# Reordered drain queues, a second output bank, and a split last step in a gated attention and expert kernel

## The diff under test

The attention output's second half of the last two turns (i = 8, 9) goes to a bank of its own, and the transpose of x in turn 9 moves behind the products 5 of unit 0. In the drain the queues of VectorE, ScalarE and TensorE get another order; the second group's routing on ScalarE and its distances on VectorE move into unit 2. On GpSimd the reciprocal deviation for the second layer norm moves from behind a turn's weight block into the middle of it. In turns 2 and 5 VectorE's weight scaling moves behind the attention's statistics. At the start the first load of x moves ahead of two weight loads. The first four down tiles of the last step run in two passes, and the last tile is computed, added and stored in two halves of 256 columns.

```diff
         def ps_out(i, j):
-            return bank[3] if j == 0 or i >= NB else bank[2]
+            return bank[3] if j == 0 else ps_tr[1] if i >= NB else bank[2]
...
+            load_x(0)
             sp.dma_start(proj_raw[:, 0:2, :], ...)   # theta_w
             sp.dma_start(proj_raw[:, 2:4, :], ...)   # phi_w
-            load_x(0)
...
# GpSimd
-            def w_sums(n):
+            def w_sums(n, between=lambda: None):
...
                 nc.gpsimd.tensor_tensor(s[:, 2], a11, a21, ALU.subtract).then_inc(w_summed, 1)
+                between()
                 pool.wait_ge(w_summed, done + 1)
...
-                if has(2):
+                def deviation():
                     inverse_deviation_2(i - 2)
+
+                if i >= 2:
+                    (w_sums, w_low_blocks, w_low_sums)[(i - 2) % 3]((i - 2) // 3, deviation)
...
# ScalarE, drain
                 route_inhibition(0)
+                hid_of(9)
                 route_weights(0)
                 gate11(0)
-                hid_of(9)
+                normalised_2(9)
                 high11(0)
                 x_high_sums(5)
-                normalised_2(9)
...
                 high12(1)
-                route_inhibition(1)
-                route_weights(1)
...
                 first_products(q)
+                if q == 2:
+                    route_inhibition(1)
+                    route_weights(1)
...
# VectorE, turns
+                if has(1):
+                    statistics_h(i)
                 if i in (2, 5):
                     weights_scale((i - 2) // 3)
                     w_in_place((i - 2) // 3)
-                if has(1):
-                    statistics_h(i)
...
# VectorE, drain
                 attention_added(8)
+                z_first(9)
+                variance_h(9)
+                statistics_2(8)
+                z_second(9)
+                route_distances(0)
+                shift_2(9)
+                sum_w(0)
+                hidden11(0)
+                attention_added(9)
+                x_sums(5)
+                statistics_2(9)
                 weights_scale(2)
+                shift_2(10)
                 w_in_place(2)
-                variance_h(9)
-                z_first(9)
-                route_distances(0)
-                z_second(9)
-                hidden11(0)
-                x_sums(5)
-                statistics_2(8)
-                sum_w(0)
-                shift_2(9)
-                attention_added(9)
-                statistics_2(9)
-                x_sums(6)
-                shift_2(10)
                 read_logits(4)
                 sum_22(0)
                 sum_21(0)
+                x_sums(6)
                 hidden22(0)
                 sum_12(0)
                 hidden21(0)
                 hidden12(0)
+                sum_u2(1)
                 x_sums(7)
                 read_logits(5)
                 route_zone(0)
-                sum_u2(1)
                 hidden11(1)
                 sum_w(1)
                 read_logits(6)
+                sum_22(1)
                 route_top(M1)
-                sum_22(1)
                 read_logits(7)
                 sum_21(1)
                 hidden22(1)
+                sum_12(1)
                 route_top(M2)
-                sum_12(1)
                 hidden21(1)
-                weights_maximum(3)
                 route_fallback()
                 hidden12(1)
+                weights_maximum(3)
                 route_mix(0)
                 coefficients(0, (0,))
                 route_z_of(1)
-                route_distances(1)
...
                 sum_u2(q)
+                if q == 2:
+                    route_distances(1)
...
# TensorE, drain
                 products7(0)
                 attention_out(9, has_of(9))
-                transpose_x(9, has_of(9))
                 router(9)
                 products5(0)
+                pe.wait_ge(acc_added, NB * CT)
+                transpose_x(9, has_of(9))
                 products4(0)
...
                 products6(q)
+                down(s, i * 4)
+                down(s, i * 4 + 1)
                 if q == 2:
                     spread_maximum(n)
-                down(s, i * 4)
-                down(s, i * 4 + 1)
...
# TensorE, end
-            for t in range(8):
-                down(STEPS - 1, t)
+            last_downs()
...
+            def last_downs():
+                s, q = STEPS - 1, UNITS - 1
+                for t in range(4):
+                    down_banks(s, t)
+                    pe.wait_ge(hl_ready, (q - 1) * 4 + 3)
+                    down_rows(s, t, DOWN[:2], ps_down[t][:])
+                for t in range(4):
+                    pe.wait_ge(hl_ready, q * 4 + 1)
+                    down_rows(s, t, DOWN[2:3], ps_down[t][:])
+                    pe.wait_ge(hl_ready, q * 4 + 3)
+                    down_rows(s, t, DOWN[3:], ps_down[t][:]).then_inc(down_mm, 1)
+                for t in range(4, 7):
+                    down(s, t)
+                down_banks(s, 7)
+                down_rows(s, 7, DOWN, ps_down[3][:, 0:D // 2], slice(0, D // 2)).then_inc(down_mm, 1)
+                pe.wait_ge(combined, s * 8 + 5)
+                down_rows(s, 7, DOWN, ps_down[0][:, 0:D // 2], slice(D // 2, D)).then_inc(down_mm, 1)
```

More of the change, by code:

```diff
@@ L416, in _ @@
             for s in range(STEPS - GROUPS, STEPS):
-                for t in range(8):
+                for t in range(8 if s < STEPS - 1 else 7):
                     sp.wait_ge(combined, s * 8 + t + 1)
@@ L420, in _ @@
                     sp.dma_start(out_v[:, n, :], acc[:, n, :]).then_inc(stored, 16)
-            sp.wait_ge(stored, 16 * NT)
+            for half in range(2):
+                n, c = acc_tile(STEPS - 1, 7), slice(half * D // 2, (half + 1) * D // 2)
+                sp.wait_ge(combined, STEPS * 8 + half)
+                sp.dma_start(out_v[:, n, c], acc[:, n, c]).then_inc(stored, 16)
+            sp.wait_ge(stored, 16 * (NT + 1))
         @block.gpsimd
@@ L477, in w_sums, with w_low_blocks @@
                 nc.gpsimd.tensor_tensor(s[:, 3], a12, s[:, 1], ALU.subtract).then_inc(w_summed, 1)
-            def w_low_blocks(n):
+            def w_low_blocks(n, between=lambda: None):
                 e, w = n // 3, n % 3
@@ L484, in w_low_blocks, with w_low_sums @@
                     nc.gpsimd.tensor_tensor(l[:, W11 + k], raw[:, 2 * k:2 * k + 2, 0:256], h[:, W11 + k], ALU.subtract)
+                between()
                 pool.wait_ge(wh_blocks, e * 5 + w * 2 + 2)
                 nc.gpsimd.tensor_tensor(l[:, W22], raw[:, 2:4, 256:512], h[:, W22], ALU.subtract).then_inc(raw_free, 1)
-            def w_low_sums(n):
+            def w_low_sums(n, between=lambda: None):
                 e, w = n // 3, n % 3
@@ L491, in w_low_sums @@
                 for n in range(4):
+                    if n == 2:
+                        between()
                     last = nc.gpsimd.tensor_tensor(wfl[e % 2][w][:, WS1 + n], sums_view(e % 2, w)[:, n],
@@ L1340, in _ @@
             hidden12(UNITS - 1)
-            for t in range(8):
+            for t in range(7):
                 combine(STEPS - 1, t)
+            for half in range(2):
+                s, n, c = STEPS - 1, acc_tile(STEPS - 1, 7), slice(half * D // 2, (half + 1) * D // 2)
+                dve.wait_ge(down_mm, s * 8 + 8 + half)
+                nc.vector.scalar_tensor_tensor(acc[:, n, c], ps_down[3 * (1 - half)][:, 0:D // 2], coef[:, s // GROUPS, n:n + 1],
+                                               acc[:, n, c], ALU.mult, ALU.add).then_inc(combined, 1)
         @block.tensor
@@ L1418, in products3, with down_banks @@
                 product(q, 1, "p3", ps_u[q % 2], False, u_mm)
-            def down(s, t):
-                e, j, rows = s // GROUPS, t // GB, slice((t % GB) * P, (t % GB + 1) * P)
+            def down_banks(s, t):
+                e = s // GROUPS
                 if s % GROUPS == 0 and t == 0:
@@ L1427, in down, with down_rows @@
                     pe.wait_ge(w_scaling, 5 * n + 1)
-                pe.wait_ge(hl_ready, (2 * s + 1) * 4 + 3 + j)
-                for n, f in enumerate((0, 2, 1, 3)):
+            def down_rows(s, t, order, ps, cols=slice(0, D)):
+                e, j, rows = s // GROUPS, t // GB, slice((t % GB) * P, (t % GB + 1) * P)
+                for n, f in order:
                     o = slot(s, f // 2, f % 2, j)
                     a, b = slot_h[:, o, rows], slot_l[:, o, rows]
-                    nc.tensor.matmul(ps_down[t % 4][:], a, wdh[e % 2][:, f, :], start=(n == 0), stop=False)
-                    nc.tensor.matmul(ps_down[t % 4][:], a, wdl[e % 2][:, f, :], start=False, stop=False)
-                    last = nc.tensor.matmul(ps_down[t % 4][:], b, wdh[e % 2][:, f, :], start=False, stop=(n == 3))
@@ L1435, in down @@
-                last.then_inc(down_mm, 1)
+                    nc.tensor.matmul(ps, a, wdh[e % 2][:, f, cols], start=(n == 0), stop=False, skip_group_check=True)
```

(21 more changed lines are left out.)

## What the kernel has to compute

```python
def reference(x, ctx, g_xattn, g_ffn, ...):          # x, ctx: (8, 256, 512) f32
    x = x + tanh(g_xattn) * xattn(layernorm(x), ctx) # 8 batches
    return x + tanh(g_ffn) * ffn(layernorm(x))       # 2048 tokens, 8 experts

def xattn(a, c):
    p = softmax(theta(c)^T @ phi(a))                 # (512, 512) for each batch
    t = p @ g(a)                                     # -> (128, 512)
    h = relu((t - mean(t)) * rsqrt(var(t) + eps) * gamma + beta)
    return out_w @ h + out_b + c

def ffn(x):                                          # dense: every expert sees every token
    w = golden_weights(x @ Wr)                       # routing weights, (tokens, 8)
    h = silu(x @ Wg[e]) * (x @ Wu[e])                # 512 -> 512
    return sum_e w[:, e] * (h @ Wd[e])               # 512 -> 512
```

## Baseline

| | before |
|---|---|
| time, median of 3 runs | 1110.09 us (1109.16 to 1112.37) |
| the profiled execution | 1113.88 us, span 1111.9 us |
| TensorE matmul busy | 1076.5 us (97%) |
| VectorE busy | 646.9 us (58%) |
| GpSimd busy | 491.6 us (44%) |
| ScalarE busy | 427.7 us (38%) |
| mean granted TensorE clock | 0.992 |
| chain that ended last | PE 84%, DVE 8%, issue 3%, POOL 3%, ACT 2% |

### Its profile

How to read it: one execution, slowest core, us unless ns; L and a number is a source line. 1 busy time by engine, 2 the same in 40 slices (tenths; PEclk the granted TensorE clock), 3 DMA queues, 4 the chain that set the end, 5 groups by cost and what they waited for, 6 DMA issues and landing times.

```text
span 1111.9 us, 13633 instructions
## 1 busy us (share of the span) xinstructions
PE 1076.5 (97%) x5034; PEld 511.7 (46%) x5034; DVE 646.9 (58%) x1108; ACT 427.7 (38%) x636; POOL 491.6 (44%) x460
## 2 busy tenths in 40 slices
PE   7999997989999999999999999999999999999998
PEld 3556553434444444444444444444444444444443
DVE  3779767777645554556455545564555555554442
ACT  3577864444324432343243423432233323331220
POOL 3269984556316531554145522553166315631110
PEclk9999998999999999999999999999999999999998
DMA  5222100111101110011101110111011101100112
GB/s 175 72 76 76 35 23 1 39 39 38 39 1 39 31 45 1 3 36 42 35 1 38 39 38 1 39 38 38 1 38 38 39 1 38 38 1 1 39 38 76
DMA packets 22065, 39.68 MB, mean 36 GB/s; under 512 B 2672, under 2 KB 3312, under 8 KB 22000
## 3 DMA queue, kind: packets, MB, share of 16 engines
q1 hardware_dynamic: 20864, 38.29, 10.4%
q10 hardware_dynamic: 1136, 0.53, 0.2%
HBM read 34.62 MB, written 4.19 MB: 35 GB/s over the span
## 4 chain that ended last, share of the span: by engine, by line
PE 84%; DVE 8%; issue 3%; POOL 3%; ACT 2%; DMA 1%; SPq 0%; DVEq 0%; POOLq 0%; ACTq 0%
PE bank L1364 16%; PE bank L1367 16%; PE bank L1366 16%; PE bank L1432 10%; PE bank L1433 10%; PE bank L1434 10%; PE bank L1482 1%; PE bank L1446 1%; PE bank L1529 1%; POOL xl L457 1%; PE bank L1442 1%; PE bank L1471 1%; DVE nmax L970 1%; PE bank L1493 1%; DMA out_bc<-in_L_xattn_out_b_dram 1%
## 5 line engine op out<-in xcount | busy, mean ns | idle before, releaser
L1364 PE MATMUL bank<-xh,wset 128*128 128x512 f16 x896 | 339.7, 379 | 5.5 <-DVE tiles L999 2.6
L1367 PE MATMUL bank<-xh,wset 128*128 128x512 f16 x896 | 339.6, 379 | 0.0
L1366 PE MATMUL bank<-xl,wset 128*128 128x512 f16 x896 | 339.6, 379 | 0.0
L509 POOL TENSOR_TENSOR slot_l<-tiles,slot_h 128x512 f16<-128x512 f32 x128 | 148.0, 1157 | 424.0 <-ACT slot_h L680 423.9
L680 ACT CAST slot_h<-tiles 128x512 f16<-128x512 f32 x128 | 79.1, 618 | 396.1 <-PE bank L1434 164.5
L1432 PE MATMUL bank<-wset,slot_h 128*128 128x512 f16 x512 | 195.3, 381 | 3.3 <-POOL slot_l L509 3.3
L1433 PE MATMUL bank<-wset,slot_h 128*128 128x512 f16 x512 | 195.3, 381 | 0.0
L1434 PE MATMUL bank<-wset,slot_l 128*128 128x512 f16 x512 | 195.1, 381 | 0.0
L1297 DVE SCALAR_TENSOR_TENSOR acc<-bank,coef,acc 128x512 f32<-128x512 f32 x128 | 95.6, 750 | 160.7 <-PE bank L1434 159.4
L999 DVE TENSOR_TENSOR tiles<-bank,tiles 128x512 f32<-128x512 f32 x160 | 110.3, 689 | 82.0 <-PE bank L1367 44.6
L1002 DVE SCALAR_TENSOR_TENSOR tiles<-bank,h_scale,tiles 128x512 f32<-128x512 f32 x160 | 119.5, 747 | 57.8 <-PE bank L1367 57.8
(11 more groups left out here) (166 smaller groups left out, 1133.2 us busy)
## 6 DMA issues: line engine op xcount, KB each, us to landing
raw<-in_L_ffn_Wg_dram SPq DMA_DIRECT2D x8, 1024.0 KB, 5.2
raw<-in_L_ffn_Wu_dram SPq DMA_DIRECT2D x8, 1024.0 KB, 5.1
raw<-in_L_ffn_Wd_dram SPq DMA_DIRECT2D x8, 1024.0 KB, 5.1
acc<-in_x_dram SPq DMA_DIRECT2D x8, 512.0 KB, 5.0
out_dram<-acc SPq DMA_DIRECT2D x16, 256.0 KB, 2.0
tiles<-in_ctx_dram SPq DMA_DIRECT2D x7, 512.0 KB, 3.7
tiles<-in_ctx_dram ACTq DMA_DIRECT2D x1, 512.0 KB, 3.9
wset<-in_L_xattn_ln_gamma_dram SPq DMA_DIRECT2D x1, 256.0 KB, 3.9
```

The lines of the kernel that those rows point to most:

```text
L509: nc.gpsimd.tensor_tensor(slot_l[:, o], of, slot_h[:, o], ALU.subtract).then_inc(hl_ready, 1)
L1364: nc.tensor.matmul(ps[:], a, xh[:, form_x, k, tok], start=(fresh and k == 0), stop=False, skip_group_check=True)
L1366: nc.tensor.matmul(ps[:], a, xl[:, form_x, k, tok], start=False, stop=False, skip_group_check=True)
L1367: last = nc.tensor.matmul(ps[:], b, xh[:, form_x, k, tok], start=False, stop=(k == 1), skip_group_check=True)
```

## On the chip

The edit hardly moved the run time (-0.31%).

The changed kernel takes 1106.42 us (median of 7 runs, 1105.20 to 1107.33) against 1109.16 us for the kernel before in the same runs: a ratio of 0.9969, 95% interval 0.9955 to 0.9983. It is 2.7 us faster, where 15 us had been forecast.

What follows compares the result with a forecast made beforehand. TensorE, busy 97% of the span, was taken to set the time; 6.5 us (end) + 9 (drain) - 0.5 for anything overlooked = 15 us faster, giving 1095 us, range 1089 to 1101 (faster 0.94, same 0.04, slower 0.02).

Steps and rivals of the forecast that it cites:

- The end: Last step: its wait and slow stretch go and the closing sum shortens by some 0.4 us, together about 6.5 us gained.
- TensorE's wait of 3.26 us: Last step's first down product waits for the last unit's hidden tile; 24 matmuls, about 5 us, put ahead remove it.
- The slow stretch of 5.93 us: Matmuls behind the last step's wait run at the lower clock; removing this was worth about half of its 5.93 us.
- The turns: Turns: splitting GpSimd's weight blocks helps where GpSimd does not wait for the second deviation; about 0 to 1 us gained.
- three waits of GpSimd, 5.7 us in all: GpSimd waits for the second deviation in three turns only; splitting its weight blocks was to help in the others.
- The counter-case in the forecast: Deviation's wait delays block and next normalisation by 5.7 us, reordered drain stalls x's low parts: 1114 us; slower, chance 0.02.
- The stall of x's low parts by 12 us more: Counter-case's second half: the reordered drain stalls x's low parts by 12 us more; both halves together eat both gains.
- The start: Kernel start: it hangs on the bias load, which does not move, so the new load order gains nothing.
- The drain: TensorE between 148 and 236 us: waits of 12.7 us mostly go, a new one of about 2 us comes; 9 us kept.
- The four waits of TensorE, 12.7 us: 148 to 236 us: attention addition 5.3, rectified tile 2.7, unit 2's first copies 2.5, VectorE's sums 2.2 us; mostly removed.
- the new waits: Drain: the last transpose of x will wait about 2 us for its statistics, with VectorE's queue there nearly full.

## Looking back

### Why the prediction was wrong

The forecast was 15 us faster, 1089 to 1101 us; the change brought 2.7 us, 1106.42 us, above the range. The cause: two parts that had been priced at about nothing cost 9 us between them, and the reordered drain, priced at 9 us of gain, gave 4. With GpSimd's second deviation alone put back behind the weight block, out of its middle, the changed kernel took 1100.84 us, 5.6 us less; the new load order alone made the kernel before 3.3 us slower (1112.11 against 1108.82 us).

| part | how measured | us |
|---|---|---|
| end: two passes, last tile in halves | alone, in the kernel before | -6.3 |
| load order at the start | alone, in the kernel before | +3.3 |
| the split: deviation in the middle of the weight block | taken out of the changed kernel | +5.6 |
| the rest of turns and drain, second bank | what is left of -2.7 | -5.3 |

These are differences of medians; by the ratios to the kernel before in the same runs the four parts are -5.3, +2.8, +4.1 and -5.0 us, up to 1.5 us apart from them. The traces agree. From the first matmul of the second turn to that of unit 3 the old front, that is, turns and drain as before, takes 225.00 us, the changed front 225.10 us, and the changed front without the split 219.76 us. So the split costs 5.3 us and the rest of the front brings 5.2 us: 4.0 us in the drain and 1.3 us in the turns.

- **The end, forecast at 6.5 us: right, and slightly high.** Put into the kernel before alone, it gave 6.3 us, and 5.6 us when added to a kernel with all the other changes (1106.42 against 1111.97 us). TensorE's wait of 3.26 us was gone, and the granted clock was 1.00 where the slow stretch had been: the 24 matmuls that need only the earlier unit covered the wait. The slow stretch of 5.93 us, half of which the forecast counted, was long in that one trace; with the old end put back into the changed kernel it lasted 3.4 us.

- **The turns, forecast at 0 to 1 us of gain: the step that failed first.** The forecast took three waits of GpSimd, 5.7 us in all, as turns in which the split does nothing, and looked for a gain in the others. But GpSimd works through its queue in order, so a wait in the middle of a block also holds the block's second half: in one turn that half began at 96.05 us, when the deviation that began at 95.40 us was through. GpSimd's waits for the deviation's input grew from 5.7 us in three to 10.2 us in five, the next turn's first deviation came late, VectorE waited 3.3 us for it, and TensorE 1.75 us for the last weight block of the turns. GpSimd's waits as a whole did not grow (39.0 us before, 38.1 us after, between 25 and 165 us); what changed is the work that stands behind them. With the deviation put back behind the block, the stretch from the second turn to unit 3 shortened by 5.34 us: 1.94 us of it from the start of unit 0 on, where TensorE's wait was, and 3.40 us in the turns, whose single steps were not measured apart.

  The counter-case in the forecast named this mechanism, with 5.7 us as its price, and the measured price is 5.6 us by medians. That the two agree so closely is luck: 5.7 us were GpSimd's waits before the change, and no row ties them to TensorE's time. The stall of x's low parts by 12 us more, the counter-case's other half, did not come, and its prices set against the forecast gains add up to about 1112 us rather than 1114. What was wrong was to treat the mechanism as unlikely, although the waits that it needs stood in the trace.

- **The start, forecast at nothing: wrong.** The chain of before began at the load of the output bias, which does not move in the queue, and the forecast took that for the only constraint. A second path was close behind: before, VectorE's statistics of the first x ended at 10.25 us, and the bias landed at 10.42 us. Those statistics stand in VectorE's queue behind a copy that needs both projection weights, and between the two VectorE had 1.63 us to spare. With 512 KB put ahead of the weights the copy starts at 10.35 us in place of 6.22, more than the spare time, so the chain begins at the second weight, and the first normalised x starts at 13.55 us in place of about 11 us. The chain shows what ended last, not what is next.

- **The drain, forecast at 9 us: right in kind, about 4 us in size.** The four waits of TensorE, 12.7 us, nearly vanished from the stretch that the forecast looked at. From unit 0 to unit 3 the old front takes 96.43 us and the changed front without the split 92.45 us: 4.0 us. The mis-sized term is that of the new waits, for which the forecast had set 2 us. All waits of TensorE between 148 and 252 us add up to 14.9 us before and, in the changed kernel without the split, to 10.6 us, 4.3 us less. The largest new one, ahead of the last transpose of x, is 4.35 us; 1.6 us are for ScalarE's first gate activation in units 0 and 1, 0.6 us stand ahead of the first down products, and in unit 2 a wait for VectorE's sums grew from 0.46 to 1.85 us, which takes back part of the 2.5 us saved at that unit's first copies. TensorE comes out of the wait of 4.35 us at the lower of its clock levels, just as it did from the old wait of 4.4 us, so the slow stretch moved and was not saved: 6.18 us of work ran in it, against 3.89 us before. The windows view of the changed kernel (stretch, length, busy and count of PE, PEld, DVE, ACT and POOL, then the clock) shows it:

```profile
189.00:195.30 6.30, 6.18 (x19) 3.33 (x20) 5.05 (x10) 2.36 (x4) 2.72 (x4) 0.51 0.00 0
```

The wait hangs on a chain through three other queues. VectorE's sums of block 5 were put behind the attention addition of turn 9; ScalarE's cast and GpSimd's low part follow them, and the last deviation and normalisation stand behind those. With the sums alone moved ahead, the wait fell to 2.49 us and the following products started 2.7 us earlier, counted from unit 0.

- **How far one profile carries.** The profiled execution of the kernel before took 1113.88 us, 4.7 us over the median. Its second turn began at 23.77 us, where the same start in the kernel with only a new end began it at 20.12 us; four matmuls of the first x (L1446) took 3.78 us there in place of 1.98 us. A difference between the ends of two traces is therefore not a difference between two kernels. Intervals inside a stretch come closer, though not always: from the second turn to unit 3 that execution took 226.8 us, with 3.4 us at the lower clock near 57 us, and the kernel with only a new end, whose front is the same, 225.00 us without.

Open: the parts were not timed in all combinations. The end and the load order were timed both ways and come out alike (6.3 and 5.6 us; 3.3 us, and 3.1 us when the order was put back in the changed kernel); how far the rest adds up is shown only by the sum above; and of the drain's single moves only the order of the sums was tried by itself. Which moves brought the new waits for the gate activations and in unit 2 is not shown.

### What to carry to other kernels

In an in-order queue, an instruction that waits should stand where nothing behind it is wanted soon: moving it ahead of work that could have filled its wait makes that work late, whatever the instruction itself gains. Before a load is moved to the front of a queue, ask what the first instruction of every engine's queue needs, since the chain that ended last hides the paths that end shortly before it. At the end of a kernel, splitting an accumulation so that the part that needs only old operands goes first turns a wait into work; here the granted clock stayed at 1.00 as well.

### What the runs showed of the hardware

VectorE operations with two inputs in SBUF took far longer while GpSimd ran a tensor operation on SBUF. Timelines at the start of turn 8, in the changed kernel, where GpSimd still has the second half of a weight block to do behind the deviation:

```profile
155.27 2.27 POOL L500 TENSOR_TENSOR wset<-wset 128x512 f16<-128x512 f32 x2
...
155.34 1.10 DVE L1076 SCALAR_TENSOR_TENSOR nmr<-mv,rstd 128x2 f32<-128x2 f32 x1 [0.56 <-POOL rstd L537]
156.36 1.72 DVE L1082 SCALAR_TENSOR_TENSOR wset<-wset,muh 128x512 f32<-128x512 f32 x1
```

and in the kernel with only the deviation put back behind the whole block, where GpSimd is at a shorter operation:

```profile
153.60 0.55 POOL L533 TENSOR_TENSOR rstdh<-veh,neg_half 128x1 f32<-128x1 f32 x1
...
153.67 0.16 DVE L1075 SCALAR_TENSOR_TENSOR nmr<-mv,rstd 128x2 f32<-128x2 f32 x1 [0.56 <-POOL rstd L537]
153.75 0.75 DVE L1081 SCALAR_TENSOR_TENSOR wset<-wset,muh 128x512 f32<-128x512 f32 x1
```

The operation on 128 x 2 elements takes 1.10 us in place of 0.16 and ends at 156.44 us, when the first of the two GpSimd operations (2.27 us for two, so to about 156.4 us) does; the next takes 1.72 us in place of 0.75. So here the split also put the second half of a block beside the operations with which VectorE opens a turn. At the start of turn 5 the same two operations met GpSimd's work either way: 0.64 and 1.72 us with the split, 0.68 and 1.29 us without. How much of the 5.6 us that the split costs comes from this was not measured apart. The Trainium skill, "SBUF — State Buffer", section "Who interferes with whom", says that a VectorE instruction with two SBUF inputs contends with a GpSimd instruction that reads SBUF, and that the port pair which they share is held as an exclusive lock. Both VectorE operations here have two SBUF inputs, and the 1.10 us, which end with the GpSimd operation, agree with it.

TensorE's wait of 2.49 us ahead of the last transpose of x, in the kernel with only VectorE's sums of block 5 moved ahead, was also followed by a stretch at the lower clock: the granted clock is 0.51 in the 3.4 us from 187.9 us on. The row gives stretch, length, busy time and count of PE, PEld, DVE, ACT and POOL, then the clock.

```profile
187.90:191.30 3.40, 3.40 (x10) 1.21 (x8) 3.37 (x8) 0.77 (x1) 0.18 (x1) 0.51 0.00 0
```
